# Perceiver block on one core: root and reciprocal of the key norms taken once per tile of 16 heads

## What was changed

The root and the reciprocal of a tile are each one instruction over 16 heads in place of two over 8. ScalarE's root now waits for both halves' sums and stands ahead of the rounding of the lower half of the tile before. VectorE runs both pieces of statistics ahead of the reciprocal, and both multiplications behind it. The semaphores count by two. The first tile keeps its halves.

```diff
+            def norm_tile(s, buf):
+                act.wait_ge(n2_ready, s * 2 + 2)
+                nc.scalar.activation(nrm[:, buf, :], n2[:, buf, :], ACT.Sqrt).then_inc(nrm_ready, 2)
...
                 if is_split(s - 1):
                     kn_high(s - 1, 1)
-                norm(s, s % KN, 0)
+                norm_tile(s, s % KN)
                 if is_split(s - 1) and split_from(s - 1) == 0:
                     kn_high(s - 1, 0)
-                norm(s, s % KN, 1)
...
+            def inverse_tile(s, buf):
+
+                dve.wait_ge(nrm_ready, s * 2 + 2)
+                nc.vector.reciprocal(rinv[:, buf, :], nrm[:, buf, :]).then_inc(rinv_ready, 2)
...
                 for half in range(2):
-                    inverse(s, s % KN, half)
                     in_gap(s, half)
+                inverse_tile(s, s % KN)
+                for half in range(2):
                     normalise(s, s % 2, s % KN, half)
```

## The computation

```python
k = split_heads(layernorm(ctx) @ wk)            # 6272 rows, 16 heads of 64
kn = k / maximum(sqrt(sum(k*k, -1)), 1e-12)     # per row and head
qn = l2norm(split_heads(layernorm(x) @ wq))
attn = einsum('bhqd,bhkd->bhqk', qn, kn)        # no softmax
out = einsum('bhqk,bhkd->bhqd', attn, v)        # so kn and ctx can be multiplied first
x = x + Q + out @ wo + bo + mlp(...)            # then a 64-row attention and a 64-row FFN
```

## Where the time went without the edit

| | before |
|---|---|
| median time | 186.24 us |
| profiled execution | 187.44 us |
| its span | 185.6 us |
| busy PE / DVE / ACT / POOL | 96% / 87% / 82% / 82% |
| the same in 88 to 100 us, of 12 us | 12.00 / 11.86 / 11.87 / 11.84 us |
| root of 8 heads on ACT, one (x98) | 213 ns |
| reciprocal of 8 heads on DVE, one (x98) | 192 ns |

### Profiler output for the unedited kernel

How to read it: one execution, slowest core, us unless ns; L and a number is a source line. 1 busy time by engine, 2 the same in 40 slices (tenths; PEclk the granted TensorE clock), 3 DMA queues, 4 the chain that set the end, 5 groups by cost and what they waited for, 6 DMA issues and landing times.

```text
span 185.6 us, 3301 instructions
## 1 busy us (share of the span) xinstructions
PE 178.7 (96%) x1000; PEld 133.4 (72%) x1000; DVE 162.3 (87%) x455; ACT 152.4 (82%) x395; POOL 152.6 (82%) x151
## 2 busy tenths in 40 slices
PE   7999997999999999999999999999999999999894
PEld 2455664768886788888888888788878788678663
DVE  1799979999989989999999999999999999954541
ACT  3466679998999999999999999999899888337241
POOL 2226988998979989999999999999988989898300
PEclk9999999999999999999999999999999999999969
DMA  5899402002002002020020100000000000000000
GB/s 157 292 301 348 153 0 57 5 0 57 2 0 60 2 2 57 0 60 0 0 57 0 50 10 4 0 0 0 0 4 2 0 2 0 0 5 4 0 4 7
DMA packets 5906, 7.88 MB, mean 42 GB/s; under 512 B 496, under 2 KB 3576, under 8 KB 5888
## 3 DMA queue, kind: packets, MB, share of 16 engines
q1 hardware_dynamic: 5520, 7.11, 12.6%
q10 hardware_dynamic: 368, 0.56, 0.9%
HBM read 7.63 MB, written 0.03 MB: 41 GB/s over the span
## 4 chain that ended last, share of the span: by engine, by line
PE 70%; POOL 10%; DVE 8%; ACT 7%; issue 2%; DMA 2%; POOLq 0%; ACTq 0%
PE ps L1012 9%; PE ps L1051 9%; PE ps L1014 9%; PE ps L1013 9%; PE ps L1043 9%; PE ps L1042 8%; PE ps L983 3%; PE ps L1134 3%; POOL kn_lo L449 3%; POOL z_lo L421 2%; ACT kn_hi L570 2%; DVE kn L775 2%; PE ps L1038 2%; DMA cst_col<-in_cols_consts 2%; DVE n L759 2%
## 5 line engine op out<-in xcount | busy, mean ns | idle before, releaser
L449 POOL TENSOR_TENSOR kn_lo<-kn,kn_hi 128x1024 fp32r<-128x1024 f32 (+1 forms) x45 | 103.5, 2310 | 6.0 <-ACT kn_hi L570 5.7
L775 DVE SCALAR_TENSOR_TENSOR kn<-rinv,ps 128x512 f32<-128x512 f32 x98 | 66.3, 677 | 1.7
L759 DVE TENSOR_REDUCE n<-k_sq 128x8 f32<-128x512 f32 x98 | 62.7, 679 | 3.0 <-ACT k_sq L585 2.5
L585 ACT ACTIVATE k_sq<-ps 128x512 f32<-128x512 f32 x98 | 53.8, 597 | 2.3 <-PE ps L1014 0.8
L570 ACT ACTIVATE kn_hi<-kn 128x512 fp32r<-128x512 f32 x86 | 54.1, 638 | 1.3 <-DVE kn L775 0.2
L1012 PE MATMUL ps<-wk_lo,zT_hi 128*128 128x512 f32 x96 | 40.4, 420 | 0.2 <-DVE zT_lo L752 0.2
L1014 PE MATMUL ps<-wk_hi,zT_hi 128*128 128x512 f32 x96 | 37.9, 395 | 0.0
L1013 PE MATMUL ps<-wk_hi,zT_lo 128*128 128x512 f32 x96 | 37.9, 394 | 0.0
L1042 PE MATMUL ps<-kn_hi,z_lo 128*128 128x512 f32 x86 | 35.7, 415 | 1.1 <-ACT kn_hi L570 1.1
L1043 PE MATMUL ps<-kn_hi,z_hi 128*128 128x512 f32 x86 | 33.9, 395 | 0.0
L1051 PE MATMUL ps<-kn_lo,z_hi 128*128 128x512 f32 x86 | 27.1, 395 | 0.0
(11 more groups left out here) (187 smaller groups left out, 186.1 us busy)
## 6 DMA issues: line engine op xcount, KB each, us to landing
ctx_s<-in_ctx SPq DMA_DIRECT2D x11, 256.0 KB, 2.8
row<-in_rows SPq DMA_DIRECT2D x1, 832.0 KB, 7.1
wk_s<-in_wk ACTq DMA_DIRECT2D x2, 256.0 KB, 4.0
wv_s<-in_wv SPq DMA_DIRECT2D x1, 512.0 KB, 5.7
wq_s<-in_wq SPq DMA_DIRECT2D x1, 512.0 KB, 4.1
out_w<-in_wo SPq DMA_DIRECT2D x1, 512.0 KB
fc_q<-in_fc SPq DMA_DIRECT2D x2, 256.0 KB, 4.9
out_w<-in_w SPq DMA_DIRECT2D x1, 256.0 KB
```

Source lines behind the costliest of these rows:

```text
L449: nc.gpsimd.tensor_tensor(kn_lo[:, buf, at:INNER], kn[:, buf, at:INNER], kn_hi[:, buf, at:INNER].bitcast(F32), ALU.subtract).then_inc(kn_l ...
L585: nc.scalar.activation(k_sq[:, buf, half * HALF:(half + 1) * HALF], k_ps[buf][:, half, :], ACT.Square).then_inc(sq_ready, 1)
L759: nc.vector.tensor_reduce(n2[:, buf, half * HH:(half + 1) * HH], heads(k_sq[:, sq, :])[:, half * HH:(half + 1) * HH, :], AX_X, ALU.add).th ...
L775: nc.vector.scalar_tensor_tensor(heads(kn[:, buf, :])[:, h, :], rinv[:, buf, h].unsqueeze(2).broadcast_to([P, HH, XD]), 1.0 / TINY, k_ps[k ...
```

## On the chip

New time over old: 1.089, so slower.

The changed kernel takes 202.56 us (median of four runs, 202.29 to 204.51) against 186.28 us for the kernel before in the same comparison. The ratio is 1.089, with a 95% interval of 1.083 to 1.094: slower. The span of the profiled execution goes from 185.6 to 200.6 us.

A forecast was written before the change was run, and what follows sets the result against it. It took the order of work on four full engines, a closed ring over ScalarE and VectorE, as the bound: some ten groups at 1.3 us more give 13 us, smaller terms about cancelling. Forecast 199.5 us, 8 times in 10 between 195 and 203.

The forecast's parts named there:

- closed ring: Key loop: sums, root, rounding, extra work, first square, next sums; 3.32 us at places 0 and 3, 3.50 at place 2.
- all four engines are full: Key loop: a tile takes 2.98 us on four full engines, so order of work counts as much as amount.
- the rounding had run while VectorE summed the second half: ScalarE before the change: lower-half rounding overlapped the sums; a root with nothing to hide behind waits 0.38 us.
- the two sums as 1.28 us: VectorE's sums of both halves of a tile, counted as 1.28 us of the 3.32 us at place 0.
- 3.03 us for place 1: Place 1, little extra work: VectorE's sequence sets the pace; sums 1.28, root 0.21, reciprocal 0.19, multiplications at most 1.35.
- the reciprocal at 0.19 us: VectorE's reciprocal in the place 1 tile, counted as 0.19 us of about 3.03.
- a group of four: Four key-loop tiles: 3.32 + 3.32 + 3.50 + 3.03 = 13.2 us in place of 11.9, 1.3 more.
- two tiles without lower-half rounding: Key loop: these two give back about as much as the last five tiles lose, perhaps 0.2 us each.
- the last tiles: Last five tiles, without extra work: become bound by VectorE and lose perhaps 0.2 us each.
- case for the other side: ScalarE's wait absorbed by a shift between engines, saving 0.1 us a tile: about 181 us; faster by over 2%, chance 0.03.
- head and tail: The parts before and behind the key loop: claimed to stay as they are.

## Looking back

### Why the prediction was right in its mechanism, and where its sum was short

**The first cause.** The tiles come in groups of four, and a tile's place in its group says what ScalarE does for it besides its keys: two tiles of the normalised context `z` at places 3 and 0, nothing but a small root at place 1, two copies out of PSUM at place 2. Each engine runs its program in order, and ScalarE and VectorE feed each other. Before, ScalarE rounded the lower half of the last tile (0.53 us to the next start) between its two roots, while VectorE finished the sums and began on the first half. The change puts the one root, which must wait for both sums, ahead of that rounding. The rounding then lies inside a closed ring: sums, root, rounding, extra work, first square, next sums. The trace of the changed kernel shows the ring at 3.40 us (places 3 and 0) and 3.59 us (place 2), against 2.95 to 3.04 before, with ScalarE idle 25.9 us in all in front of the root. Two late tiles at place 2 have no lower half to round, and they take 3.17 and 3.18 us. In runs: moving the second root ahead of the rounding, with no instruction added or removed, took the kernel of 186.22 us to 196.47; with the rounding put ahead of the root again, the changed kernel fell from 202.56 to 194.31. That is about half of the loss.

**The second cause, behind the first.** VectorE cannot begin the first half of its multiplications until the reciprocal of the whole tile is done, and this waits for the root of the last sum. Sums, root, reciprocal and multiplications make a second loop of 3.17 us a tile, 0.2 us more than before. It is the other half of the loss: with the rounding put ahead of the root the kernel still took 8.1 us more than before, and its tiles took those 3.17 us. With the old two roots on ScalarE and only VectorE's part of the change, the kernel took 193.36 us, 7.1 us more than before. The 10.3 us of the order alone and the 8.1 us that are left with the rounding first add up to 18.4, not to the 16.3 of the whole change: at each place the longer loop sets the time.

**The prediction, step by step.**

- It said that all four engines are full, so that order counts as much as amount. The results bear it out: with 48 roots and 48 reciprocals fewer the kernel is 8.9% slower, and a mere swap on ScalarE costs 10.3 us.
- It said that the rounding had run while VectorE summed the second half. That holds in part: in the tile of the kernel before whose sums start at 90.40 us, the rounding starts at 91.34 us, the sums hand over to the first reciprocal at 91.60, and the second root starts at 91.87.
- It said that the tile becomes a closed ring of 3.32 us at places 0 and 3 and 3.50 at place 2. Measured: 3.40 and 3.59. The missing 0.08 to 0.09 is mostly the handover: the sum took the two sums as 1.28 us, but the root starts 1.37 us after they start; what lies behind it agrees within 0.01.
- It said 3.03 us for place 1, bound by VectorE. Measured: 3.18. This is the term of the sum that was mis-sized most, and with it the second cause was all but missed: at 3.03 a tile VectorE's loop would have cost 0.05 us over 2.98, and it costs 0.2. The sum added durations and left out what lies between engines: sums to root 1.37, root to reciprocal 0.32, reciprocal to multiplication 0.28, two multiplications 1.21. The forecast also priced the reciprocal at 0.19 us, and the one of 16 heads takes 0.25.
- It gave a group of four 13.2 us instead of 11.9. Measured between 94 and 108 us: 13.57, against 11.94 for the same tiles before. Over the forty tiles after tile 4 the starts of the sums give 137.43 us against 123.25, so 14.2 more, where about 12 was forecast: 13 for ten groups, less about 1 for two tiles without lower-half rounding. Those two took 3.17 and 3.18 us in place of 3.59, which is 0.8 for both.
- It gave the last tiles 0.2 us more each. From tile 44 to tile 48 they took 13.04 us against 11.68, 0.34 each; the same VectorE term is short there (3.17 a tile, where nothing else delays it).
- Its case for the other side was that ScalarE's wait would be absorbed by a shift between the engines, which would have given 181 us. Nothing absorbed it.
- It left head and tail as they are. From tile 2 to tile 48 the loop grew by 16.07 us (141.07 to 157.14), what lies before shrank by 0.22 and what lies behind by 0.85, which makes the 15.0 us of the spans. The first 15.5 us of the tail are alike in both. Its last part, with 88 matmuls in each, takes 11.45 us at a mean granted clock of 0.85 of full speed before and 10.60 us at 0.96 after; in one of the page's forty slices the clock of the kernel before falls to 6 tenths, between the levels of 1.2 and 2.4 GHz. The 0.85 us go with that clock, but no run separates them. The medians differ by 16.3 because the profiled execution of before was 1.2 us over its median.

So the direction, the ring and its place were right. 202.56 us lies in the range of 195 to 203, but near its end: the forecast of 199.5 meant 13.3 us of added time, and the measured 16.3 are 3.0 more. Of these, about 2 come from the forty tiles, where the handovers between engines were left out. The rest is the balance of smaller terms: the tiles ahead of and behind the forty, the shorter head and tail, and the profiled execution of before lying 1.2 us over its median.

The Trainium skill, page "Perfetto Trace Analysis", section "Identifying the Most-Contended Engine", ranks VectorE, ScalarE and GpSimd by occupancy and says to work on the most contended engine first. In this loop that ranking decides nothing: before the change these three were busy 11.86, 11.87 and 11.84 of 12 us, and the change took work from two of them. The section "Optimization Strategy" of the same page of the Trainium skill says to find an engine's gaps and the semaphore that ends them. By that the trace agrees: the gap in front of the root, 25.9 us, ended by the sums, points at the ring.

### What to carry to other kernels

When two in-order engines feed each other, merging two small instructions makes the merged one wait for the later input; follow the ring once round and ask which work that used to fill the wait now stands behind it. Add up a ring by start-to-start distances, handovers included, not by durations: in the changed kernel that was 0.09 us from sums to root and 0.1 us from root to reciprocal, in some forty tiles. If a merged instruction must wait, put independent work ahead of it: the rounding ahead of the root was worth 8.3 us. And check that the saved instruction is worth the loss of the half-tile overlap; here it was not in any of the four arrangements measured (193.36 to 202.56 us against 186.2).

### What the hardware showed that was not expected

The root on ScalarE costs the same for 16 columns as for 8 (216 and 213 ns), but the reciprocal on VectorE does not: by shape, in the changed kernel,

```profile
L775 DVE RECIPROCAL rinv<-nrm 128x16 f32<-128x16 f32 x48 | 12.1, 253 | 8.8 <-ACT nrm L599 7.3
L916 DVE RECIPROCAL t_r<-t_std 128x64 f32<-128x64 f32 x4 | 2.2, 550 | 3.2 <-ACT t_std L685 1.6 <-ACT t_std L688 1.5
L741 DVE RECIPROCAL ln_r<-ln_std 128x4 f32<-128x4 f32 x11 | 1.9, 170 | 0.0
L770 DVE RECIPROCAL rinv<-nrm 128x8 f32<-128x8 f32 x2 | 0.4, 196 | 0.0
```

From 8 to 16 columns it grows by 57 ns and from 16 to 64 by 297 ns, 6 to 7 ns a column. So merging two reciprocals of 192 ns into one of 253 saves 131 ns of VectorE's busy time a tile, where merging two roots of 213 ns into one of 216 saves 210 on ScalarE. The Trainium skill, page "VectorE: DVE Perf Modes", section "Walkthrough: the 8-slice pipeline in each mode", says that the reciprocal is an iterative divide with a repeat count of 8. An estimate from the VectorE clock of 0.96 GHz on that page of the Trainium skill would be 8.3 ns a column, if each repeat took a cycle. The trace shows somewhat less, 6 to 7 ns, and that is the figure to use here.
